# Channel attention: other engines and another order at its start, in two of its sixteen units and at its end

## What was changed

Five places. At the start, the second batch's rows are loaded into two buffers that are free then, GpSimd and VectorE each split one source of the first two batches, TensorE does 14 transposes ahead of its first projection and takes the products with the weights' high parts first. In the loop, GpSimd instead of VectorE splits the value weights of the next couple (unit 9), and unit 14 of a couple but the last begins like a short unit: output projection, then the next queries ahead of the scores. At the end VectorE scales all eight batches in order, where GpSimd had done three of them; for the last batch (sum of tokens) and the last two (sum of squares) TensorE accumulates two products instead of another engine's adding. Code that only moves is left out.

```diff
+def keep_busy(pe, bank, ident, count):
+    for _ in range(count):
+        pe.transpose(bank, ident[:, :], ident[:, :])
...
+        second = ahead.rows, square
...
-        def short(i):
+        def short_tail(i):
             return BATCH - 2 <= i % UNITS < UNITS - 2
+        def short_head(g, i):
+            return short_tail(i) or i % UNITS == UNITS - 2 and (g < COUPLES or i < 0)
+        def query_bank(g, i):
+            return ps_b if (g, i) != (1, 0) and short_head(g, i - 2) else ps_a
+        def output_bank(g, i, m):
+            return ps_b if m == 1 and not short_head(g, i + 1) else ps_a
...
+            for rows, a in zip(second, (z, c)):
+                sp.dma_start(rows[:, :, :], batch_rows(a, 1)).then_inc(second_loaded, 16)
             load_qb(0)
-            load_zu(1, 1)
             load_wo(0)
             sp.wait_ge(w_split, 2)
             load_wv(0)
+            load_zu(1, 2)
             sp.dma_start(bo_col[:, :], bo).then_inc(bo_loaded, 16)
-            load_zu(1, 2)
...
-            queries(1, 0)
-            keys(1, 0)
+            keep_busy(pe, ps_t[0][:, 0, :], ident, 14)
+            pe.wait_ge(x_rounded, of(1, 0, 2, 1))
+            first_project(0, ps_a).then_inc(q_summed, 1)
+            first_project(1, ps_b).then_inc(k_summed, 1)
...
-                if short(b):
+                if short_head(g, b):
                     contract_output(g, b - 1, 0)
...
-                if there(2):
+                if there(2) and not short_tail(b):
                     values(g, b + 2, 0)
...
             for m in range(CT):
                 contract_output(COUPLES, UNITS - 1, m)
+            means(BATCH - 1)
             variances(BATCH - 2)
-            means(BATCH - 1)
             variances(BATCH - 1)
...
-            roots(0, EARLY, 1)
+            roots(0, EARLY + 1, 2)
+            squares(BATCH - 2)
             squares(BATCH - 1)
-            for n in range(EARLY, BATCH):
-                act.wait_ge(vars_summed, n + 1)
-                act.activation(var[:, n, :], variance_bank(n), ACT.Ln, bias=eps[:, 0:1]).then_inc(logged, 1)
-            roots(EARLY, BATCH, 4)
+            logarithm_of_bank(BATCH - 2)
+            logarithm_of_bank(BATCH - 1)
+            roots(BATCH - 2, BATCH, 4)
...
+            def split_wv(count):
+                pool.wait_ge(wv_rounded, 1 * count)
+                pool.tensor_tensor(wv_lo[:, :, :].rearrange("p s o -> p (s o)"), wv_raw,
+                                   wv_hi[:, :, :].rearrange("p s o -> p (s o)").bitcast(F32), ALU.subtract).then_inc(wv_split, 1)
...
+                if b == BATCH + 1 and there(UNITS):
+                    split_wv(g + 1)
...
-            normalise(0, 1)
-            sum_squares(BATCH - 1)
-            normalise(1, 1)
-            normalise(EARLY, 2)
...
-                    if b == BATCH + 1 and there(UNITS):
-                        split_wv(g + 1)
-                    split_output(g, b)
...
-            sum_tokens(BATCH - 1)
+            normalise(0, 1)
             centre(BATCH - 1)
-            for n in (2, 3, 4):
+            for n in range(1, BATCH - 2):
                 normalise(n, 1)
-            for n in (6, 7):
+            for n in (BATCH - 2, BATCH - 1):
                 normalise(n, 2)
```

More of the change, by code:

```diff
@@ L460, in channel_attention @@
             sem(n) for n in ("presummed", "means_summed", "centred", "squared", "sq_summed", "vars_summed", "var_kept", "logged", "rooted"))
-        normed, first_stored, stored = [sem(f"normed{i}") for i in range(2)], sem("first_stored"), sem("stored")
+        normed, first_stored, stored = sem("normed"), sem("first_stored"), sem("stored")
         block = ctx.enter_context(nc.Block())
@@ L474, in of_v, with rows_of @@
             return at(g, UNITS, i // UNITS * UNITS + 2 * min(i % UNITS, BATCH - 1) + half)
+        def rows_of(g, i, source):
+            return second[source][:, :, :] if (g, i) == (1, 1) else zu[:, source * CT:(source + 1) * CT, :]
         def weights_at(g, i):
@@ L500, in mean_bank, with squares_of @@
             return ps_b[:, :] if n < BATCH - 2 else ps_s[:, n - (BATCH - 2), 1, :]
+        def squares_of(n):
+            return square if n < BATCH - 1 else pr[0]
         def variance_bank(n):
@@ L580, in _, with store @@
             sp.dma_start(ahead.pieces[1][:, :, :], w_after[1].rearrange("(t p) n -> p t n", p=P)).then_inc(following.piece_loaded[1], 16)
-            def store(b, by, count, signal):
-                sp.wait_ge(normed[by], count)
+            def store(b, signal):
+                sp.wait_ge(normed, b + 1)
                 sp.dma_start(batch_rows(out, b), acc[:, b, :, :]).then_inc(signal, 16)
[L586 to L590, removed]
+            store(0, first_stored)
+            store(1, stored)
+            store(2, stored)
             sp.wait_ge(first_stored, 16)
             sp.dma_start(ahead.rows[:, :, :], batch_rows(out, 0)).then_inc(following.rows_loaded, 16)
-            store(5, 0, 3, stored)
-            store(6, 1, 4, stored)
-            store(7, 1, 5, stored)
+            for b in range(3, BATCH):
+                store(b, stored)
             sp.wait_ge(stored, 16 * (BATCH - 1))
@@ L663, in mix @@
                     pe.wait_ge(v_kept, of_v(g, b, 1))
-                pe.wait_ge(added, of(g, b - 1, CT, int(short(b))))
-                if there(2) and not short(b):
+                pe.wait_ge(added, of(g, b - 1, CT, int(short_head(g, b))))
+                if there(2) and not short_head(g, b):
                     pe.wait_ge(q_kept, of(g, b + 2, 1, 0))
@@ L691, in contract_output @@
                 for w, o in ((wo_lo, o_hi), (wo_hi, o_lo), (wo_hi, o_hi)):
-                    mm = pe.matmul(output_bank(b, m)[:, :], w[:, m * P:(m + 1) * P], o[b % 2][:, :], start=(w is wo_lo),
+                    mm = pe.matmul(output_bank(g, b, m)[:, :], w[:, m * P:(m + 1) * P], o[b % 2][:, :], start=(w is wo_lo),
                                    stop=(w is wo_hi and o is o_hi))
@@ L698, in means @@
                 pe.wait_ge(mean_made, 1)
-                pe.wait_ge(presummed, n + 1)
+                if n < BATCH - 1:
+                    pe.wait_ge(presummed, n + 1)
                 if n < EARLY:
@@ L706, in means @@
                 pe.wait_ge(centred, n)
-                pe.matmul(mean_bank(n), mean_of[:, :], token_sum[:, :], start=True, stop=True).then_inc(means_summed, 1)
+                if n < BATCH - 1:
+                    pe.matmul(mean_bank(n), mean_of[:, :], token_sum[:, :], start=True, stop=True).then_inc(means_summed, 1)
+                    return
+                for m in range(CT):
+                    pe.wait_ge(added, of(COUPLES, UNITS - 1, CT, m))
+                    mm = pe.matmul(mean_bank(n), mean_of[:, :], acc[:, n, m, :], start=(m == 0), stop=(m == CT - 1))
+                mm.then_inc(means_summed, 1)
             def variances(n):
@@ L712, in variances @@
                     return
-                pe.wait_ge(sq_summed, n + 1)
+                if n < BATCH - 2:
+                    pe.wait_ge(sq_summed, n + 1)
+                else:
+                    pe.wait_ge(squared, n + 1)
                 if n < EARLY:
@@ L720, in variances, with first_project @@
                     pe.wait_ge(centred, n)
-                pe.matmul(variance_bank(n), mean_of[:, :], square[:, 0, :], start=True, stop=True).then_inc(vars_summed, 1)
-            queries(1, 0)
-            keys(1, 0)
+                if n < BATCH - 2:
+                    pe.matmul(variance_bank(n), mean_of[:, :], square[:, 0, :], start=True, stop=True).then_inc(vars_summed, 1)
+                    return
+                for m in range(CT):
+                    mm = pe.matmul(variance_bank(n), mean_of[:, :], squares_of(n)[:, m, :], start=(m == 0), stop=(m == CT - 1))
+                mm.then_inc(vars_summed, 1)
+            def first_project(part, bank):
+                for half in range(2):
+                    here = slice(half * TOK, (half + 1) * TOK)
+                    for w, x in ((w_hi, x_hi), (w_hi, x_lo), (w_lo, x_hi)):
+                        if w is w_lo:
+                            pe.wait_ge(w_split, part + 1)
+                        elif x is x_lo:
+                            pe.wait_ge(x_split, of(1, 0, 2, 1))
+                        else:
+                            pe.wait_ge(w_rounded, part + 1)
+                        for s in range(SLOTS):
+                            mm = pe.matmul(bank[:, here], w[:, part, half * SLOTS + s, :], x[0][:, s, here],
+                                           start=(s == 0 and w is w_hi and x is x_hi), stop=(s == SLOTS - 1 and w is w_lo),
+                                           skip_group_check=True)
+                return mm
+            keep_busy(pe, ps_t[0][:, 0, :], ident, 14)
+            pe.wait_ge(x_rounded, of(1, 0, 2, 1))
+            first_project(0, ps_a).then_inc(q_summed, 1)
+            first_project(1, ps_b).then_inc(k_summed, 1)
             pe.wait_ge(q_kept, of(1, 0, 1, 0))
```

(159 more changed lines are left out.)

92 lines of the change are left out of this document (7 added, 85 removed).

## The program it belongs to

```python
h = einsum('od,bdl->bol', Wq[i], z[:, :, s:e]) + einsum('od,bdl->bol', Wi[i], u[:, :, s:e])   # i: two halves of l
q, k, v = split(concatenate(chunks, axis=2), 3, axis=1)        # 16 heads of 64 rows, 512 columns
score = einsum('bndi,bndj->bnij', q + r_w_bias[None, :, :, None], k) * SCALE
attn_vec = einsum('bnij,bndj->bndi', softmax(score, axis=-1), v)
x = einsum('od,bdl->bol', Wo, attn_vec) + bo[None, :, None] + z
return (x - mean(x, axis=1)) * rsqrt(var(x, axis=1) + LN_EPS)
```

## Where the time went without the edit

| what | value |
|---|---|
| time, median of three | 3866.14 us |
| profiled execution | 3868.89 us, span 3867.0 us |
| TensorE busy in the span | 3467.3 us (90%) |
| VectorE | 2383.2 us (62%) |
| ScalarE | 1834.6 us (47%) |
| GpSimd | 2003.2 us (52%) |

### Profiler output for the unedited kernel

One profiled execution on the slowest core, in us unless ns is written; L12 is line 12 of the kernel. 1 busy time (PEld: TensorE's weight loads), 2 busy tenths in 40 slices (PEclk: granted clock), 3 DMA queues, 4 the chain that ended last, 5 costly groups with the idle time before them and its releaser, 6 DMA issues. The chain is left out here.

```text
span 3867.0 us, 59877 instructions
## 1 busy us (share of the span) xinstructions
PE 3467.3 (90%) x23584; PEld 2683.4 (69%) x23584; DVE 2383.2 (62%) x2935; ACT 1834.6 (47%) x4242; POOL 2003.2 (52%) x1048
## 2 busy tenths in 40 slices
PE   8989999999999999589989996999878888888876
PEld 5868778877877887378877775888755655655543
DVE  2445665565566566567778875555448677776771
ACT  1134654565465456467767764444433233333321
POOL 2135655565566556345556663545425555556562
PEclk9989999999999999799999998999989989999888
DMA  3331211121121111201021112100030000000000
GB/s 129 100 123 45 78 56 57 66 68 57 45 83 51 57 55 66 74 34 37 29 77 50 45 61 68 40 23 23 17 130 12 8 10 17 18 17 1 12 11 17
DMA packets 109774, 189.88 MB, mean 49 GB/s; under 512 B 13504, under 2 KB 32192, under 8 KB 108864
## 3 DMA queue, kind: packets, MB, share of 16 engines
q1 hardware_dynamic: 107328, 181.97, 13.8%
q10 hardware_dynamic: 2176, 4.19, 0.3%
HBM read 160.97 MB, written 25.17 MB: 48 GB/s over the span
## 5 line engine op out<-in xcount | busy, mean ns | idle before, releaser
L973 POOL TENSOR_TENSOR l_pr<-l_pr,l_inv 128x1024 f32<-128x1024 f32 x256 | 479.6, 1894 | 394.6 <-DVE l_inv L1036 394.6
L846 ACT ACTIVATE l_pr<-l_ps_s,l_top 128x512 f32<-128x512 f32 x512 | 348.1, 689 | 362.0 <-DVE l_top L1032 283.3
L1472 POOL TENSOR_TENSOR tok_pr<-tok_pr,tok_ma 128x1024 f32<-128x1024 f32 x128 | 305.1, 2407 | 280.5 <-DVE tok_pr L1837 280.5
L2614 POOL TENSOR_TENSOR rec_rs<-rec_sE,rec_rT 128x1024 f32<-128x1024 f32 x128 | 321.8, 2514 | 241.0 <-DVE rec_sE L3005 230.6
L968 POOL TENSOR_TENSOR l_x_lo<-ahead_piece,l_x_hi 128x1024 fp32r<-128x1024 f32 (+1 forms) x94 | 294.7, 3136 | 171.5 <-ACT l_x_hi L830 171.5
L1032 DVE TENSOR_REDUCE l_top<-l_ps_s 128x2 f32<-128x1024 f32 x256 | 303.8, 1218 | 10.7 <-PE l_ps_s L646 10.6
L3005 DVE TENSOR_TENSOR_SCAN rec_sE<-rec_wE,rec_ps_v 128x1024 f32<-128x1024 f32 x128 | 292.7, 2287 | 4.5
L656 PE MATMUL l_ps_t<-l_ident,l_pr 128*128 128x128 f32 x2048 | 276.3, 278 | 13.3 <-DVE l_pT L1040 6.0
L656 PEld LDWEIGHTS l_ps_t<-l_ident,l_pr 128*128 128x128 f32 x2048 | 225.7, 141 | 81.3 <-issue 61.8
L1718 ACT ACTIVATE tok_pr<-tok_pr,tok_shift 128x256 f32<-128x256 f32 x512 | 253.6, 497 | 15.6 <-DVE tok_shift L1845 14.3
L607 PE MATMUL l_ps_b<-l_x_hi,l_w_lo 128*128 128x256 f32 x768 | 222.5, 290 | 0.0
(11 more groups left out here) (392 smaller groups left out, 9901.1 us busy)
## 6 DMA issues: line engine op xcount, KB each, us to landing
ahead_piece<-x SPq DMA_DIRECT2D x64, 512.0 KB, 3.9
ahead_piece<-in_c SPq DMA_DIRECT2D x64, 512.0 KB, 4.8
ahead_rows<-x SPq DMA_DIRECT2D x20, 512.0 KB, 3.7
ahead_piece<-in_L_w_qk SPq DMA_DIRECT2D x16, 512.0 KB, 6.7
x<-tok_xb SPq DMA_DIRECT2D x16, 512.0 KB, 2.8
l_xt<-in_xT SPq DMA_DIRECT2D x8, 512.0 KB, 6.3
l_ct<-in_cT SPq DMA_DIRECT2D x8, 512.0 KB, 7.3
l_xn<-in_x SPq DMA_DIRECT2D x8, 512.0 KB, 4.8
```

The source lines that it names most:

```text
L846: act.activation(pr[t][:, h, :], ps_s[:, t % 2, h, :], ACT.Exp, bias=top[:, t, h:h + 1], accum_out=mass[:, t, h:h + 1]).then_inc(exped, 1)
L973: pool.tensor_tensor(pr[t][:, :, :], pr[t][:, :, :], inv[:, t, :].unsqueeze(2).to_broadcast([P, 2, FEAT]), ALU.mult).then_inc(scaled, 1)
L1472: pool.tensor_tensor(tile, tile, ma[u][:, :, :].rearrange("p t k -> p (t k)").unsqueeze(1).to_broadcast([P, 2, TT * TOK]), ALU.add).then_i ...
L2614: pool.tensor_tensor(rs[j % 2][:, :, :], sE[j % 2][:, :, :], rT[s][:, :, :], ALU.mult).then_inc(rs_made, 1)
```

## On the chip

Run time stayed within half a per cent, down by 0.42%.

The changed kernel takes 3850.74 us (median of eight runs, 3846.05 to 3853.42), the kernel before 3867.05 us in the same comparison (eight runs): a ratio of 0.9958, with a 95% interval of 0.9948 to 0.9969. The forecast was 3849 us. The profiled execution took 3853.42 us.

A forecast was written before the change was run, and what follows sets the result against it. In the channel attention TensorE is nearly always busy, so its idle waits were taken to count. Gains of 6 us (start), 7 (loop) and 4 (end) summed to 17 us, giving 3849 us, range 3839 to 3860.

The forecast's parts named there:

- The sum: Whole kernel: 6 us at the start, 7 in the loop and 4 at the end, 17 us, so 3849 us.
- The loop: Two of sixteen units, in three passes: together 10 us if all of it reaches the end, counted as 7.
- Unit 9: Loop: GpSimd's split of the value weights fits into its 6.36 us idle time, gaining about 1.7 us a pass.
- Unit 14: Loop: the next query projection, put before the waiting score, fills two waits for exponentials, some 1.5 us a pass.
- The start: Start of channel attention: own buffer, two-engine split, high halves first and warm-up let second batch begin near 222, gaining 6 us.
- The end: Last scalings: VectorE alone should be done sooner than beside GpSimd, and matrix products take over sums; 4 us.
- What the forecast named without a price: End: matrix products take over the sums of the last batches; no separate size within the end's 4 us.
- The stores: End: the stores of 4 MB limit the gain there to 4 us.
- The way to slower: GpSimd's later split delays scaling, keys and values come late, 5 us a pass; start's gain lost: 3875 us; slower 0.05.

## Afterwards

### Why the prediction was right

The main cause of the gain, its largest single part, is the waiting that TensorE lost in the loop. With the loop's two changes alone put back, the loop took 7.79 us more, and the kernel 3860.88 us, 0.13% under the kernel before instead of 0.42%; the start and the end make the rest. The layer gained 13.84 us between the two profiles: 3.82 at the start, 7.84 in the loop, -3.18 in the last two units, 5.36 behind them.

- **The sum.** The forecast added 6 us at the start, 7 in the loop and 4 at the end, 17 us, and gave 3849 us. The median is 3850.74, 16.3 us below the kernel before in the same comparison. The three pieces in which the change acts add up to 17.02 us in the profiles; that this is the sum of the forecast is luck, since the start was put 2.2 us too high, the loop 0.8 and the end 1.4 us too low, and these errors cancelled.
- **The loop, counted as 7 of a possible 10 us.** Unit 9 was costed at 1.7 us a pass from the wait for VectorE's copy (1.02 us) and the one for GpSimd's scaling behind it, on the ground that GpSimd stood idle for 6.36 us there. Units 9 and 10, over which the loss was spread, gained 1.84 us a pass (37.99 to 36.15 us). The split takes GpSimd 4.59 us and fits nearly into its idle time. Unit 14 was costed at 1.5 us a pass and gave 0.80: the two waits for exponentials (0.64 and 0.77 us) went, and a new one of 0.67 us, for GpSimd's scaling at the turning behind the queries, took their place. The sum didn't ask who would be waited for next; the cut from 10 to 7 us covered for that, but without a reason from any row. The loop's piece gave 7.84 us.
- **The start, mis-sized: 6 us forecast, 3.82 measured.** The forecast let the second batch begin 6 us sooner, near 222, and counted all of it. It began 4.81 us sooner after the layer's first instruction (12.29 us against 17.10). The next chain then ended later: the value weights are loaded into the piece that VectorE's two weight splits set free, and the first value product waited 1.56 us for them. The forecast counted splitting the second batch's rows on two engines as a help, which was not tested. The change splits the first batch's rows in the same way, and there it was a cost: with VectorE alone splitting them the start was 1.08 us shorter. The buffer is what the gain rests on: with the shared buffer put back, in the new order of the work, the start was 4.40 us longer, more than the whole gain. Leaving out the 14 warm-up transposes cost 0.5 to 0.7 us, since most of a cold start disappears in the same wait for the value weights.
- **The end, 4 us forecast, 5.36 measured.** The argument held, that VectorE alone is done sooner than two engines at once: five scalings took it 5.76 us, and 10.52 us with GpSimd scaling beside it; with the scalings shared again the end took 24.86 us instead of 21.72. What the forecast named without a price is the larger part: the last scaling ended 6.32 us sooner after the last unit's output split (15.11 us instead of 21.43), and 4.16 of these came because the last inverse square roots, for which the last two scalings wait, were ready sooner (12.72 us instead of 16.88); 2.15 came from these two scalings themselves. Behind the 4.16 stand the matrix products in place of additions and the new order, and how they share it was not tested. The stores did not limit the end as much as was assumed: they landed in 5.4 us each (median) instead of 3.4, and the time from the last scaling to the next layer grew only from 5.65 to 6.61 us.
- **The last two units, which the forecast did not count.** They took 41.34 us in the changed kernel's profile and 38.16 before. TensorE's granted clock there was 0.78 and 0.81 of full speed, before 0.84 and 0.90. The same code took between 35.47 and 41.34 us in six profiles (the changed kernel's and those of five variants that leave these units as they are), with the granted clock at 1.00 and 0.90 in the shortest. The kernel before lies inside that range, so these 3.18 us are not shown to come from the change; the profiled execution of the changed kernel was also the slowest of the eight timed. What decides in which execution the clock falls there was not settled.
- **The way to slower,** GpSimd's longer split holding back the scaling, is there, but small: in unit 10 of each pass the scaling starts right behind the split, TensorE's weight load waits 0.27 us for it, and the unit is 0.25 us longer than its neighbours. It was feared at 5 us a pass, together with late keys and values.

The two engines in each other's way: VectorE's two weight splits, of two operands in SBUF each, took 4.52 us while GpSimd subtracted beside them for 3.32 us, and 2.35 us without it. The Trainium skill, "SBUF — State Buffer", section "Who interferes with whom", says that a VectorE instruction with two SBUF inputs contends with a GpSimd instruction that reads SBUF, and that the port pair which the two share is an exclusive lock. The trace agrees: GpSimd's subtraction ended at 214.90, and from there to the end of the two weight splits, at 217.12, it was 2.2 us, nearly all of the 2.35 us that they take without it.

The clock at the start: in the kernel before, the first projection's products began every 0.21 us from 217.20 to 222.46 and every 0.12 us from 222.87 on, the low and the high one of the two levels (1.2 and 2.4 GHz). The Trainium skill, "TensorE: Matmul & The Clock Gate", section "What's actually happening", says that throttled is the default and activity releases it; the trace agrees, since behind 14 transposes the first four products of the projection took 1.20 us and the next four already 0.74, where without the transposes they took 1.19 and 1.22. In this kernel that was worth 0.5 to 0.7 us. It was not certain either: in another run with the same transposes the granted clock was 0.56 over 3.9 us of the projection (1.00 in the changed kernel), and the first output split came 0.24 us later.

### What to carry to other kernels

Where one engine is busy nearly all the time, look for the few units that take longer than their neighbours, and move what sits in front of the waited-for instruction to an engine that is idle just then: the idle time in front of that engine's next instruction is the room it has. A wait that is removed uncovers the next one, so read who would release the same instruction a moment later before counting the whole of it. Giving VectorE and GpSimd halves of one elementwise job with both operands in SBUF can be slower than VectorE alone, at 2.10 us against 1.15 us for each of five scalings here.

### What the runs showed of the hardware that was not expected

Sharing the first batch's subtraction between VectorE and GpSimd made the chain 1.03 us longer (weight splits done at 217.12 instead of 216.09), though each had only half of the columns. And the same two units, with the same code, took from 35.47 to 41.34 us from one execution to the next as TensorE's granted clock went from 1.00 and 0.90 to 0.78 and 0.81, a spread of 5.87 us (5.67 of it TensorE's busy time for the same products), more than a third of what the whole change brought.
